# Graph attention and two-of-eight experts on one Trainium2 core: expert phase started with one tile, router table's work split

## The chip, the cores and the metric

The program runs on one core of one Trainium2 chip. The metric is the device time of one execution in microseconds (us); three executions of the kernel before are shown, and one more was taken with the hardware profiler. Engines are called as in the profile: PE is TensorE, PEld its weight loads, DVE is VectorE, ACT is ScalarE, POOL is GpSimd, SP is SyncE.

## The reference, cut to what matters

```python
def ref(x, adj, W, a, gate_w, gate_b, W1, b1, W2, b2):   # x: 64 graphs x 128 nodes x 128, f32
    # 1. graph attention on the normalised rows, added to x
    h = layernorm(x); Wh = h @ W
    e = leaky_relu((Wh @ a1)[:, :, None] + (Wh @ a2)[:, None, :], 0.2)
    x = x + softmax(where(adj > 0, e, -9e15), axis=2) @ Wh
    # 2. router: two of eight experts for each of the 8192 rows
    xf = layernorm(x).reshape(-1, 128)
    top2_vals, top2_idx = top_k(softmax(xf @ gate_w + gate_b), 2)
    # 3. experts 128 -> 256 -> 128, weighted sum, added to x
    for e in range(8):
        y = gelu(xf @ W1[e] + b1[e], approximate=False) @ W2[e] + b2[e]
        out += cw[:, e] * y           # cw: top2_vals at top2_idx, else 0
    return x + out
```

## The kernel before, in words

**Attention phase.** The 64 graphs are worked in eight groups of eight (`GB`). For each group PE projects, scores and attends, ACT does the exponentials and copies, DVE adds the result to x in `rows`, computes the layernorm's statistics and the router, and gives each row one of 28 classes (`NC`), one for each pair of experts. Counts of classes, summed on PE (`count_ranks`) and copied by ACT (`copy_rank`), give each row its place in a list sorted by class (`slots`, `sum_slots`, `store_slots`). POOL writes the rows to that place in HBM, one indirect DMA for each graph (`sort_rows`, L360). The last two groups are sorted at the end, eight DMAs each.

**Table.** After the last group DVE builds the unit table (L959 to L1038). A tile is 128 sorted rows, a unit is one tile with one of its experts; there are 64 tiles (`NT`) and up to 155 units (`NU`), two units to a word of the table. First come constants (L960 to L974: `slot_no`, `unit_no`, `expert_no`, `value_cols`, `bounds`, `lower`, `member`), then a running sum over the classes (`cum`), then `find_rows(c)` for c = 0 to 3 (L986 to L998): four instructions over 16 tiles each, which give in `row_of` the HBM row from which each place of a tile is read. The rest finds which expert has which tile (`here`, `used`, `place_in`, `units`), PE sums it up (L1205 to L1212), and the words land in `table`. Each instruction there waits for the one before through the semaphore `table_step`, by its count.

**Expert phase.** POOL loads tile q by an indirect DMA (`load_tile`, L390); for every 16th it waits for the `find_rows` of these 16 (`rows_known`), and it runs up to 24 tiles ahead (`XR`). The first load waits for all sorted rows. From tile 22 on, loads alternate with stores (`store_tile`, L396), which wait for combines. ACT normalises a tile into `xn` (`normalise`, L556; four buffers), PE transposes it (`turn`, L1224; two places in `q_ps`), ACT copies it back into `xnT` (`copy_xnT`, L561). For a unit PE then does `up` (L1235, two times 128 columns in f32, two passes each), ACT does Gelu with bias (`gelu`, L547, for both units of a pair when both are done), PE does `down` (L1254 for the bias row, L1256), DVE adds the weighted result to `rows` (`combine`, L1055). The unit's first-layer weights are copied by DVE into one of seven buffers (`copy_weights`, L1042), six units ahead (`AHEAD`).

The order on each engine is written out by hand. PE turns tiles 0, 1 and 2, waits for the table, reads two words (`load_word`), does `up` 0 and 1, and then for each pair j: turn j + 3, `up` of pair j + 1, word j + 2, `down` of pair j. ACT normalises tiles 0 to 4 with the copies of tiles 0 to 2 between, and then after each pair's Gelu copies one tile and normalises one. DVE reads four words, copies the weights of units 0 to 5, and then for each unit n: weights of unit n + 6, (for even n) a word, combine n. So the `up` of a pair waits for weights that DVE copies behind the first combine of an earlier pair:

```python
            for n in range(NU):
                if n + AHEAD < NU:
                    copy_weights(n + AHEAD, expert_in(words[(n + AHEAD) // 2], n % 2))
                if n % 2 == 0 and n + 2 + AHEAD < NU:
                    words.append(load_word((n + 2 + AHEAD) // 2))
                combine(n, words[n // 2])
```

Of the kernel before, what the change touches and what calls it, by code (L numbers as in the profile page):

```python
# [15 lines left out]
E = 8  # L16
# [34 lines left out]
def build(nc, x, adj, W, a, gate_w, gate_b, W1, b1, W2, b2, out, sorted_rows):  # L51
# [7 lines left out]
    with ExitStack() as ctx:  # L59
# [117 lines left out]
        hid = sb("hid", [P, HR, HC, P])  # L177

# [44 lines left out]
        table_step = sem("table_step")  # L223
        table_done = sem("table_done")
# [187 lines left out]
        def _(act):  # L412
# [127 lines left out]
            copy_rank(NG - 1)  # L540

# [34 lines left out]
        @block.vector  # L576
        def _(dve):
# [308 lines left out]
            for i in range(NG):  # L886
# [23 lines left out]
                if i == 0:  # L910
# [16 lines left out]
                    nc.vector.tensor_copy(experts[64:65, :, B2C:WCOLS], b2_raw[64:65, :, :]).then_inc(b2_step, 1)  # L927
            slots(NG - 2)
# [19 lines left out]
            pair_chosen(NG - 1)  # L948
            slots(NG - 1)
# [6 lines left out]
            def table_wait(n):  # L956
                dve.wait_ge(table_step, n)

            nc.vector.tensor_tensor(cum[:, 0, :], base, region[:, :], ALU.subtract)  # L959
            nc.vector.tensor_copy(slot_no[:, :], slot_i[:, :])  # L960
            nc.vector.tensor_copy(unit_no[:, :], unit_i[:, :])
            nc.vector.tensor_scalar(expert_no[:, :], place[:, :], -1.0, float(E), ALU.mult, ALU.add)
            nc.vector.tensor_scalar(value_cols[:, 0, E:E + 1], part[:, :], 1.0, None, ALU.add)
            nc.vector.tensor_scalar(value_cols[:, 1, E:E + 1], part[:, :], float(E), float(E), ALU.mult, ALU.add)
            nc.vector.tensor_scalar(bounds[:, 0:1], part[:, :], float(P), None, ALU.mult)
            nc.vector.tensor_scalar(bounds[:, 1:2], part[:, :], float(P), float(P), ALU.mult, ALU.add).then_inc(table_step, 1)
            table_wait(1)
            nc.vector.tensor_scalar(value_cols[:, 0, 0:E], expert_no[:, :], float(TF), None, ALU.mult)
            nc.vector.tensor_copy(value_cols[:, 1, 0:E], expert_no[:, :])
            nc.vector.tensor_tensor(lower[:, :, :], expert_no[:, None, :].broadcast_to([P, E, E]),  # L970
                                    expert_no[:, :, None].broadcast_to([P, E, E]), ALU.is_lt)
            for k in range(2):
                nc.vector.tensor_tensor(member[:, k, :, :], pair[:, None, k, :].broadcast_to([P, E, NC]),
                                        expert_no[:, :, None].broadcast_to([P, E, NC]), ALU.is_equal)  # L974
            nc.vector.tensor_scalar(skip[:, :], cum[:, 0, :], -1.0, float(REGION), ALU.mult, ALU.add).then_inc(table_step, 1)
            k = 0
            for step in (1, 2, 4, 8, 16):
                table_wait(2 + k)
# [5 lines left out]
            table_wait(7)  # L984

            def find_rows(c):  # L986
                if c >= 1:
# [3 lines left out]
                                        after[:, None, :].broadcast_to([P, 16, NC]), ALU.is_ge).then_inc(table_step, 1)  # L991
                table_wait(3 * c + 8)
                nc.vector.tensor_tensor(passed[:, :, :], passed[:, :, :], skip[:, None, :].broadcast_to([P, 16, NC]),
                                        ALU.mult).then_inc(table_step, 1)
                table_wait(3 * c + 9)
                nc.vector.tensor_reduce(row_f[:, :], passed[:, :, :], AX_X, ALU.add).then_inc(table_step, 1)
                table_wait(3 * c + 10)
# [74 lines left out]
        def _(pe):  # L1072
# [228 lines left out]
```

## Time and profile before

| what | value |
|---|---|
| runs shown, without the profiler | 375.03, 377.21, 374.33 us; median 375.03 |
| profiled execution | 378.29 us, of which 376.0 us from first to last instruction (the span) |
| mean granted TensorE clock in it | 0.845 of full speed |
| busy over the span | PE 288.2, PEld 258.2, DVE 226.8, ACT 213.6, POOL 223.7 us |
| DMA | 24.42 MB, 65 GB/s on the mean |

All times inside an execution count from its first instruction. "Busy" is time in instructions; PE's are pipelined and their ends are modelled. A row of the timeline has start, duration, engine, line, operation and tiles; rows that follow each other closely are merged and counted (x8). In brackets stands how long the engine had been idle before and what released it; "issue" means that the engine waited for nothing that the profile shows. The granted clock is a share of 2.4 GHz: 1.00 is 2.4 GHz, 0.50 is 1.2 GHz.

### The profile page before, as it was taken

What the parts mean: (1) busy time and instruction counts of PE and PEld (TensorE: products, weight loads), DVE (VectorE), ACT (ScalarE), POOL (GpSimd) and SP (SyncE); (2) the same over time, 40 slices, a digit from 0 to 9 for tenths busy, and PEclk for the clock granted to TensorE, in tenths of its full rate; (3) what the DMA queues carried; (4) which work ended last, traced back from release to release, by engine and by line L of the source; (5) the groups of instructions that cost most, each with busy time, mean ns of one, the idle gap of its engine ahead of it and who ended that gap; (6) DMA issues with size and microseconds to landing.
All of it is one profiled execution on the core that took longest, in us unless ns stands there. A gap on an engine that the chain in (4) does not pass through costs nothing.

```text
span 376.0 us, 8451 instructions
## 1 busy us (share of the span) xinstructions
PE 288.2 (77%) x2109; PEld 258.2 (69%) x2117; DVE 226.8 (60%) x962; ACT 213.6 (57%) x670; POOL 223.7 (59%) x249
## 2 busy tenths in 40 slices
PE   7488878878769694222027999999999999999990
PEld 4256657756656474211026999999999999999980
DVE  4132987887975859866950555555565555555540
ACT  3337277755744544000007888888888888856540
POOL 5710330128676374887767760677777777777772
PEclk9958698898985658855556999999999999999996
DMA  7960400351301010111111210111212111111110
GB/s 202 310 168 2 113 0 18 96 153 55 103 32 38 31 38 30 48 51 55 53 46 54 62 56 2 40 54 55 62 52 58 58 54 59 52 58 50 51 58 21
DMA packets 26706, 24.42 MB, mean 65 GB/s; under 512 B 3987, under 2 KB 23587, under 8 KB 26662
## 3 DMA queue, kind: packets, MB, share of 16 engines
q0 software_dynamic: 6144, 13.32, 11.2%
q1 hardware_dynamic: 20518, 10.58, 10.7%
q8 instruction: 20, 0.33, 0.4%
q14 instruction: 24, 0.20, 0.2%
HBM read 15.14 MB, written 8.75 MB: 64 GB/s over the span
## 4 chain that ended last, share of the span: by engine, by line
PE 52%; POOL 21%; DVE 11%; issue 9%; DMA 2%; ACT 2%; POOLq 0%; DVEq 0%; ACTq 0%
PE at_ps L1256 20%; PE wh_ps L1235 19%; POOL sorted_rows L360 13%; POOL rstd L369 4%; PE wh_ps L1115 3%; PE at_ps L1254 2%; PE q_ps L1224 2%; DVE rows L640 2%; DVE bn L660 1%; DVE bn L668 1%; ACT wh L441 1%; DVE lrelu L613 1%; PE at_ps L1162 1%; PE q_ps L1103 1%; DMA xnT<-in_x 1%
## 5 line engine op out<-in xcount | busy, mean ns | idle before, releaser
L547 ACT ACTIVATE hid<-wh_ps,unit_w 128x128 f32<-128x128 f32 x310 | 88.4, 368 | 28.3 <-PE wh_ps L1235 28.0
L1055 DVE SCALAR_TENSOR_TENSOR rows<-at_ps,rows 128x128 f32 x155 | 54.4, 351 | 81.6 <-PE at_ps L1256 58.5
L1256 PE MATMUL at_ps<-experts,hid 128*128 x620 | 94.3, 287 | 0.0
L360 POOL DMA_INDIRECT sorted_rows<-rows,pos x64 | 64.0, 1001 | 38.2 <-DVE pos L807 20.9
L1235 PE MATMUL wh_ps<-xnT,unit_w 128*128 x620 | 83.7, 279 | 0.9 <-ACT xnT L561 0.9
L1256 PEld LDWEIGHTS at_ps<-experts,hid 128*128 128x128 f32 x620 | 81.7, 192 | 1.9
L396 POOL DMA_INDIRECT out_x<-rows x64 | 62.4, 974 | 32.5 <-DVE rows L1055 21.3
L1235 PEld LDWEIGHTS wh_ps<-xnT,unit_w 128*128 128x128 f32 x620 | 77.0, 195 | 1.1 <-issue 1.1
L390 POOL DMA_INDIRECT rows<-sorted_rows,row_of x64 | 61.2, 956 | 20.8 <-issue 16.8
L1042 DVE COPY unit_w<-experts 128x258 f32 x155 | 48.1, 313 | 1.8 <-issue 1.8
L556 ACT ACTIVATE xn<-rows 128x128 f32<-128x128 f32 x64 | 31.0, 484 | 25.3 <-DMA rows<-sorted_rows,row_of 25.2
L1254 PE MATMUL at_ps<-experts,ones_bf 65*128 x155 | 34.8, 224 | 0.0
L369 POOL TENSOR_TENSOR rstd<-stat,minus_half 128x16 f32<-128x16 f32 (+1 forms) x8 | 18.8, 2345 | 25.9 <-DVE stat L687 25.9
L1115 PE MATMUL wh_ps<-w_ext,xT 128*128 128x146 f32 x128 | 22.9, 346 | 10.0 <-ACT xT L424 10.0
L1115 PEld LDWEIGHTS wh_ps<-w_ext,xT 128*128 128x128 f32 x128 | 21.3, 238 | 11.8 <-issue 9.4
L1162 PE MATMUL at_ps<-wh,probsT 128*128 128x139 f32 x128 | 23.9, 358 | 0.3 <-ACT probsT L476 0.2
L1162 PEld LDWEIGHTS at_ps<-wh,probsT 128*128 128x128 f32 x128 | 22.7, 260 | 1.8 <-issue 1.1
L312 POOL TENSOR_TENSOR rstd_start<-stat_start,minus_half 128x8 f32<-128x8 f32 x4 | 7.0, 1750 | 27.1 <-DVE stat_start L595 27.1
L1224 PE MATMUL q_ps<-ident,xn 128*128 128x128 f32 x64 | 18.2, 284 | 5.2 <-ACT xn L556 4.1
L467 ACT ACTIVATE probs<-lrelu,less_max 128x128 f32<-128x128 f32 x64 | 19.5, 386 | 2.3 <-DVE less_max L618 2.3
L640 DVE SCALAR_TENSOR_TENSOR rows<-at_ps,rowinv,xnT 128x128 f32<-128x128 f32 x64 | 20.5, 345 | 0.4
L561 ACT ACTIVATE xnT<-q_ps 128x128 f32<-128x128 f32 x64 | 17.7, 276 | 5.2 <-PE q_ps L1224 0.2
(189 smaller groups left out, 401.1 us busy)
## 6 DMA issues: line engine op xcount, KB each, us to landing
xnT<-in_x SPq DMA_DIRECT2D x8, 512.0 KB, 4.6
adj_sb<-in_adj SPq DMA_DIRECT2D x8, 512.0 KB, 5.3
experts<-in_L_ffn_W SPq DMA_DIRECT2D x1, 1024.0 KB, 6.8
experts<-in_L_ffn_W SPq DMA_DIRECT2D x2, 512.0 KB, 8.2
sorted_rows<-rows,pos POOLq DMA_INDIRECT x64, 2.3
rows<-sorted_rows,row_of POOLq DMA_INDIRECT x64, 2.5
out_x<-rows POOLq DMA_INDIRECT x64, 2.3
w_raw<-in_L_gnn_W SPq DMA_DIRECT2D x1, 64.0 KB, 3.3
```

The lines of the kernel that those rows point to most:

```text
L360: nc.gpsimd.indirect_dma_start(out=sorted_rows, out_offset=bass.IndirectOffsetOnAxis(ap=pos[:, t:t + 1], axis=0), in_=rows[:, t + 1, 0:ROW ...
L369: nc.gpsimd.tensor_tensor(rstd[:, i % 2, 0:w], stat[:, 5, 0:w], minus_half[:, 0:w], ALU.pow)\
L390: nc.gpsimd.indirect_dma_start(out=rows[:, q + 1, 0:ROW].bitcast(I32), out_offset=None, in_=sorted_rows.bitcast(I32), in_offset=bass.Indir ...
L396: nc.gpsimd.indirect_dma_start(out=out_v, out_offset=bass.IndirectOffsetOnAxis(ap=rows[:, q + 1, TOK:TOK + 1].bitcast(I32), axis=0), in_=r ...
L547: last = nc.scalar.activation(hid[:, n % HR, c, :], of_unit(wh_ps, n, HC * P)[:, c * P:(c + 1) * P], ACT.Gelu, bias=unit_w[:, n % WR, B1 + ...
L1042: nc.vector.tensor_copy(unit_w[:, n % WR, :], experts[:, bass.ds(e, 1), 0:W2C]).then_inc(weights_ready, 1)
L1055: nc.vector.scalar_tensor_tensor(out=o, in0=of_unit(at_ps, n, P), scalar=rows_flat[:, bass.ds(at + e + CW, 1)], in1=o, op0=ALU.mult, op1=A ...
L1115: last = nc.tensor.matmul(dst[:, o * WE:(o + 1) * WE], xT[:, k, :], w_ext[:, :], start=True, stop=True)
L1162: last = nc.tensor.matmul(dst[:, o * (WK + 1):(o + 1) * (WK + 1)], probsT[:, k, :], wh[:, g % WB, k, :], start=True, stop=True)
L1235: last = nc.tensor.matmul(of_unit(wh_ps, n, HC * P)[:, c * P:(c + 1) * P], unit_w[:, n % WR, c * P:(c + 1) * P], xnT_flat[:, bass.ds(at, P ...
L1254: nc.tensor.matmul(of_unit(at_ps, n, P), ones_bf[0:65, 0:P], b2_rows, start=True, stop=False)
L1256: last = nc.tensor.matmul(of_unit(at_ps, n, P), hid[:, n % HR, c, :], experts[:, bass.ds(e, 1), W2C + c * P:W2C + (c + 1) * P], start=Fals ...
```

## The change

The change has five parts. (1) PE turns tile 0 alone before the first `up`; tiles 1 to 5 are turned behind the `up` of the first pairs, and from tile 6 on as before. ACT follows: two tiles before the first Gelu, tiles 2 to 7 in the pauses of the first pairs. (2) ACT does a Gelu of one column after its last router work, so that Gelu's table is loaded there. (3) The constants of the table, and the addition of the two halves of `member`, go ahead of `slots(NG - 1)`. (4) Only `find_rows(0)` is done in the table; the others are done in the expert loop at n = 4, 20 and 36, ahead of that unit's weight copy, with a semaphore of their own (`row_step`). (5) DVE reads the first words one at a time, each ahead of its two weight copies. The counts of `table_step` are renumbered.

```diff
@@ ACT
             copy_rank(NG - 1)
+            nc.scalar.activation(gelu_first[:, :], half_col[:, :], ACT.Gelu)
...
-            for q in range(5):
+            for q in range(2):
                 normalise(q)
-                if q >= 2:
-                    copy_xnT(q - 2)
+                copy_xnT(q)
             for n in range(NU):
                 gelu(n)
-                if n % 2 == 1:
+                if n == 1:
+                    normalise(2)
+                    copy_xnT(2)
+                    normalise(3)
+                elif n == 3:
+                    copy_xnT(3)
+                    normalise(4)
+                    normalise(5)
+                elif n == 5:
+                    copy_xnT(4)
+                    copy_xnT(5)
+                    normalise(6)
+                    normalise(7)
+                elif n % 2 == 1:
                     if n // 2 + 3 < NT:
                         copy_xnT(n // 2 + 3)
                     if n // 2 + 5 < NT:
@@ DVE
+            def table_constants():
+                nc.vector.tensor_copy(slot_no[:, :], slot_i[:, :])
+                nc.vector.tensor_copy(unit_no[:, :], unit_i[:, :])
...
+                last.then_inc(table_step, 1)
+                table_wait(2)
+                nc.vector.tensor_tensor(member[:, 0, :, :], member[:, 0, :, :], member[:, 1, :, :], ALU.add).then_inc(table_step, 1)
...
             pair_chosen(NG - 1)
+            table_constants()
             slots(NG - 1)
             sum_slots(NG - 1)
             store_slots(NG - 1)
...
             def find_rows(c):
                 if c >= 1:
                     dve.wait_ge(rows_known, c)
                 at = slot_no[:, 16 * c:16 * c + 16]
                 nc.vector.tensor_tensor(passed[:, :, :], at[:, :, None].broadcast_to([P, 16, NC]),
-                                        after[:, None, :].broadcast_to([P, 16, NC]), ALU.is_ge).then_inc(table_step, 1)
-                table_wait(3 * c + 8)
+                                        after[:, None, :].broadcast_to([P, 16, NC]), ALU.is_ge).then_inc(row_step, 1)
+                dve.wait_ge(row_step, 3 * c + 1)
...
-            for c in range(4):
-                find_rows(c)
+            find_rows(0)
...
-            words = [load_word(j) for j in range(AHEAD // 2 + 1)]
-            for n in range(AHEAD):
-                copy_weights(n, expert_in(words[n // 2], n % 2))
+            words = []
+            for j in range(AHEAD // 2):
+                words.append(load_word(j))
+                copy_weights(2 * j, expert_in(words[j], 0))
+                copy_weights(2 * j + 1, expert_in(words[j], 1))
+            words.append(load_word(AHEAD // 2))
             for n in range(NU):
+                if n in (4, 20, 36):
+                    find_rows(n // 16 + 1)
                 if n + AHEAD < NU:
                     copy_weights(n + AHEAD, expert_in(words[(n + AHEAD) // 2], n % 2))
@@ PE
-                if 2 <= q < 5:
+                if 2 <= q < 6:
                     pe.wait_ge(xnT_ready, q - 1)
...
-                    if n < 6 or n // 2 + 2 >= NT:
+                    if n < 8 or n // 2 + 2 >= NT:
                         pe.wait_ge(xnT_ready, min(n // 2 + 1, NT))
...
-            for q in range(3):
-                turn(q)
+            turn(0)
             pe.wait_ge(table_ready, 1)
-            words = [load_word(j) for j in range(2)]
+            words = [load_word(0)]
             up(0, words[0])
             up(1, words[0])
+            turn(1)
+            words.append(load_word(1))
             for j in range((NU + 1) // 2):
                 n = 2 * j
-                if j + 3 < NT:
+                if 3 <= j and j + 3 < NT:
                     turn(j + 3)
                 for k in range(2, 4):
                     if n + k < NU:
                         up(n + k, words[j + 1])
+                if j < 2:
+                    turn(j + 2)
+                elif j == 2:
+                    turn(4)
+                    turn(5)
                 if n + 4 < NU:
                     words.append(load_word(j + 2))
                 for k in range(2):
```

## Rows read from the trace of the kernel before

**Rows 1.** Windows: us, busy of PE, PEld, DVE, ACT, POOL (instructions), clock, DMA.
```profile
193.80:204.00 10.20, 4.18 (x16) 3.34 (x17) 2.16 (x9) 4.59 (x11) 7.64 (x8) 0.50 0.18 49
```

**Rows 2.** The chain that ended last, where the sort ends.
```profile
191.31 2.44 DMA sorted_rows<-rows,pos
```

**Rows 3.** Timeline, DVE at the end of the router and in the table.
```profile
174.17 0.39 DVE L798 TENSOR_TENSOR slot<-rank,chosen 128x224 f32<-128x224 f32 x1 [2.77 <-ACT rank L487]
...
176.17 0.69 DVE L973 TENSOR_TENSOR member<-pair,expert_no 128x224 f32<-128x224 f32 x2
...
180.59 0.62 DVE L990 TENSOR_TENSOR passed<-slot_no,cum 128x448 f32<-128x448 f32 x1
...
182.77 0.62 DVE L990 TENSOR_TENSOR passed<-slot_no,cum 128x448 f32<-128x448 f32 x1
...
190.00 1.56 DVE L1031 TENSOR_TENSOR units<-unit_no,unit_at 128x1280 bf16<-128x1280 f32 x1
...
194.08 0.23 DVE L1037 SCALAR_TENSOR_TENSOR table<-wh_ps,odd_units 1x80 int32<-1x80 f32 x1
```

**Rows 4.** Timeline, POOL: three of the sort's last scatters.
```profile
183.01 1.22 POOL L360 DMA_INDIRECT sorted_rows<-rows,pos  x1 [0.30 <-issue]
...
190.04 0.96 POOL L360 DMA_INDIRECT sorted_rows<-rows,pos  x1 [0.30 <-issue]
...
191.31 1.09 POOL L360 DMA_INDIRECT sorted_rows<-rows,pos  x1 [0.30 <-issue]
```

**Rows 5.** Timeline, all engines, start of the expert phase.
```profile
196.15 1.70 DVE L1042 COPY unit_w<-experts 128x258 f32 x7 [1.83 <-issue]
196.58 0.95 POOL L390 DMA_INDIRECT rows<-sorted_rows,row_of  x1 [0.30 <-issue]
196.61 0.49 ACT L556 ACTIVATE xn<-rows 128x128 f32<-128x128 f32 x1 [22.48 <-DMA rows<-sorted_rows,row_of]
...
197.16 0.47 PE L1224 MATMUL q_ps<-ident,xn 128*128 128x128 f32 x1 [3.38 <-ACT xn L556]
...
201.20 1.78 PEld L1235 LDWEIGHTS wh_ps<-xnT,unit_w 128*128 128x128 f32 x8 [1.15 <-issue]
...
202.35 1.28 ACT L547 ACT_TABLE_LOAD   x1
...
203.65 1.14 ACT L547 ACTIVATE hid<-wh_ps,unit_w 128x128 f32<-128x128 f32 x4
...
204.66 0.29 ACT L561 ACTIVATE xnT<-q_ps 128x128 f32<-128x128 f32 x1
204.81 0.52 ACT L556 ACTIVATE xn<-rows 128x128 f32<-128x128 f32 x1
204.98 0.10 PEld L1254 LDWEIGHTS at_ps<-experts,ones_bf 65*128 65x128 bf16 x1
...
205.20 1.16 ACT L547 ACTIVATE hid<-wh_ps,unit_w 128x128 f32<-128x128 f32 x4
```

**Rows 6.** Windows of a quarter us, columns as in rows 1: the clock's rise.
```profile
204.75:205.00 0.25, 0.25 (x4) 0.15 (x2) 0.00 (x0) 0.25 (x3) 0.25 (x1) 0.90 0.15 51
```

**Rows 7.** Timeline, DVE and PEld in the steady loop.
```profile
209.32 0.29 DVE L1042 COPY unit_w<-experts 128x258 f32 x1
...
209.89 0.35 DVE L1055 SCALAR_TENSOR_TENSOR rows<-at_ps,rows 128x128 f32 x1 [0.28 <-issue]
...
210.53 0.97 PEld L1235 LDWEIGHTS wh_ps<-xnT,unit_w 128*128 128x128 f32 x8
...
211.17 0.35 DVE L1055 SCALAR_TENSOR_TENSOR rows<-at_ps,rows 128x128 f32 x1 [0.73 <-PE at_ps L1256]
...
212.65 0.97 PEld L1235 LDWEIGHTS wh_ps<-xnT,unit_w 128*128 128x128 f32 x8
...
220.84 0.35 DVE L1055 SCALAR_TENSOR_TENSOR rows<-at_ps,rows 128x128 f32 x1 [0.57 <-PE at_ps L1256]
...
221.89 0.35 DVE L1055 SCALAR_TENSOR_TENSOR rows<-at_ps,rows 128x128 f32 x1 [0.37 <-issue]
```

More of the change, by code:

```diff
@@ L177, in build @@
         hid = sb("hid", [P, HR, HC, P])
+        gelu_first = sb("gelu_first", [P, 1])
         consts = sem("consts")
@@ L223, in build @@
         table_step = sem("table_step")
+        row_step = sem("row_step")
         table_done = sem("table_done")
@@ L927, in _, with table_wait @@
                     nc.vector.tensor_copy(experts[64:65, :, B2C:WCOLS], b2_raw[64:65, :, :]).then_inc(b2_step, 1)
+            def table_wait(n):
+                dve.wait_ge(table_step, n)
+            def table_constants():
+                nc.vector.tensor_copy(slot_no[:, :], slot_i[:, :])
+                nc.vector.tensor_copy(unit_no[:, :], unit_i[:, :])
+                nc.vector.tensor_scalar(expert_no[:, :], place[:, :], -1.0, float(E), ALU.mult, ALU.add)
+                nc.vector.tensor_scalar(value_cols[:, 0, E:E + 1], part[:, :], 1.0, None, ALU.add)
+                nc.vector.tensor_scalar(value_cols[:, 1, E:E + 1], part[:, :], float(E), float(E), ALU.mult, ALU.add)
+                nc.vector.tensor_scalar(bounds[:, 0:1], part[:, :], float(P), None, ALU.mult)
+                nc.vector.tensor_scalar(bounds[:, 1:2], part[:, :], float(P), float(P), ALU.mult, ALU.add).then_inc(table_step, 1)
+                table_wait(1)
+                nc.vector.tensor_scalar(value_cols[:, 0, 0:E], expert_no[:, :], float(TF), None, ALU.mult)
+                nc.vector.tensor_copy(value_cols[:, 1, 0:E], expert_no[:, :])
+                nc.vector.tensor_tensor(lower[:, :, :], expert_no[:, None, :].broadcast_to([P, E, E]),
+                                        expert_no[:, :, None].broadcast_to([P, E, E]), ALU.is_lt)
+                for k in range(2):
+                    last = nc.vector.tensor_tensor(member[:, k, :, :], pair[:, None, k, :].broadcast_to([P, E, NC]),
+                                                   expert_no[:, :, None].broadcast_to([P, E, NC]), ALU.is_equal)
+                last.then_inc(table_step, 1)
+                table_wait(2)
+                nc.vector.tensor_tensor(member[:, 0, :, :], member[:, 0, :, :], member[:, 1, :, :], ALU.add).then_inc(table_step, 1)
             slots(NG - 2)
@@ L954, in _ @@
             base = rank[:, (NG - 1) % 2, GB, :]
[L956 to L974, printed above, removed]
+            nc.vector.tensor_tensor(cum[:, 0, :], base, region[:, :], ALU.subtract).then_inc(table_step, 1)
+            table_wait(4)
             nc.vector.tensor_scalar(skip[:, :], cum[:, 0, :], -1.0, float(REGION), ALU.mult, ALU.add).then_inc(table_step, 1)
@@ L983, in _ @@
             after = cum[:, k % 2, :]
-            table_wait(7)
+            table_wait(10)
             def find_rows(c):
@@ L995, in find_rows @@
-                table_wait(3 * c + 9)
-                nc.vector.tensor_reduce(row_f[:, :], passed[:, :, :], AX_X, ALU.add).then_inc(table_step, 1)
-                table_wait(3 * c + 10)
+                                        ALU.mult).then_inc(row_step, 1)
+                dve.wait_ge(row_step, 3 * c + 2)
+                nc.vector.tensor_reduce(row_f[:, :], passed[:, :, :], AX_X, ALU.add).then_inc(row_step, 1)
+                dve.wait_ge(row_step, 3 * c + 3)
                 nc.vector.tensor_tensor(row_of[:, 16 * c:16 * c + 16], at, row_f[:, :], ALU.add).then_inc(rows_known, 1)
-            for c in range(4):
-                find_rows(c)
+            find_rows(0)
@@ L1002, in _ @@
             nc.vector.tensor_tensor(before[:, :], after, skip[:, :], ALU.add)
-            nc.vector.tensor_scalar(until[:, :], after, bounds[:, 1:2], None, ALU.min)
-            nc.vector.tensor_tensor(member[:, 0, :, :], member[:, 0, :, :], member[:, 1, :, :], ALU.add)\
-                .then_inc(table_step, 1)
-            table_wait(20)
+            nc.vector.tensor_scalar(until[:, :], after, bounds[:, 1:2], None, ALU.min).then_inc(table_step, 1)
+            table_wait(11)
             nc.vector.tensor_scalar(before[:, :], before[:, :], -float(REGION), bounds[:, 0:1], ALU.add, ALU.max)\
@@ L1008, in _ @@
                 .then_inc(table_step, 1)
-            table_wait(21)
+            table_wait(12)
             nc.vector.tensor_tensor(here[:, :], before[:, :], until[:, :], ALU.is_lt).then_inc(table_step, 1)
-            table_wait(22)
+            table_wait(13)
             nc.vector.tensor_tensor(here_e[:, :, :], member[:, 0, :, :], here[:, None, :].broadcast_to([P, E, NC]), ALU.mult)\
                 .then_inc(table_step, 1)
-            table_wait(23)
+            table_wait(14)
             nc.vector.tensor_reduce(used[:, :], here_e[:, :, :], AX_X, ALU.max).then_inc(table_step, 1)
-            table_wait(24)
+            table_wait(15)
@@ L1029, in _ @@
                 .then_inc(table_step, 1)
-            table_wait(29)
+            table_wait(20)
             nc.vector.tensor_tensor(units[:, :, :], unit_no[:, None, :].broadcast_to([P, E, UP]),
```

15 lines of the change are left out of this document (7 added, 8 removed).

## The prediction, made before the changed kernel ran

> **What bounds the kernel now.** I read the windows by stage first, then the chain, then the timeline around the start of the expert phase, then its steady loop. From 164 us on POOL issues the sort's row scatters one after another, and DVE builds the unit table beside them. The last scatter lands at 191.31 + 2.44 = 193.75 [rows 2], and only then may the first tile be loaded back. TensorE is busy 4.18 of the 10.20 us up to 204 and has its low granted clock, 0.50, 1.2 GHz [rows 1]. The table is done at 194.31 [rows 3], but TensorE asks for it only after three turns, so the first `up` begins at 201.20, and ScalarE's first use of the normaliser stands at 196.61 after an idle time of 22.48 [rows 5]. From there TensorE has no pause: a pair of units takes 212.65 - 210.53 = 2.12 us [rows 7], until the tail. So a change can give time between 193.75 and the moment at which the loop runs without pause, and every later pause of TensorE is lost for good. As yardstick I take the `up` of pair 5 (units 10 and 11), whose weight load stands at 212.65.
>
> **Table constants, later rows, Gelu table: nothing on the path by themselves.** The constants go into the wait for the last ranks, where DVE idles 2.77 us before 174.17 [rows 3]. What stood between that multiplication and the first membership comparison is 2.0 us, of which some 0.8 us are the slot sum and store, left in place. With the two comparisons (0.69) and the addition (0.4) the moved part is about 2.1 us: it fits, with 0.6 us to spare. Past that it would delay the last slots; POOL asks for these only some 11 us before the end of its last scatter at 192.4 (eight of 1.26 to 1.5 us), at 181. Three of the four row searches leave too: one is 182.77 - 180.59 = 2.18 us, so 6.5 us, and the table comes about 8.3 us earlier, at 186. Nothing waits for that: the weights were ready at 197.9 for an `up` at 201.2. The added Gelu of one column lies in ScalarE's 22.48 us. The 1.28 us of table load at 202.35 was itself hidden: Gelu ended at 203.65 + 1.14 = 204.79, while TensorE was in `up` until about then, and `down` came 0.19 us later [rows 5]. In the new order it would have been in the way, so its removal is a condition of the next part and no term of its own.
>
> **The sort's end moves, by -0.6 to +0.5 us.** A scatter takes 0.96 us on POOL, but one that begins while DVE multiplies or compares two tensors is held: the one at 183.01 (0.38 before the comparison of 182.77 ended) took 1.22, that at 191.31 took 1.09, 0.13 more, as the unit comparison ended only at 191.56, while the one at 190.04, 0.04 us behind the start of that 1.56 us comparison, was not held [rows 3, 4]. In all, five scatters (183.01 and 191.31 among them) lost 1.1 us. In the new order three searches are gone from there; the first begins 1.5 us sooner for the constants gone, at 180.59 - 2.18 - 1.5 = 176.9, with its multiplication right behind its comparison of 0.62, at 177.6 to 178.2, and the unit comparison comes at 190.0 - 6.5 - 1.5 - 0.3 = 181.7 and lasts to 183.2. Scatters are 1.265 us apart (190.04 to 191.31), so counted back ten from 191.31, less what four of them lost, one begins at 177.7: held, about 0.4 us; the next begin at 179.4, 180.6 and 181.9, and the last falls 0.2 us into the unit comparison and loses 1.25. Sum 1.65, the end 0.5 later than now. Were the first not held, a scatter would slip past at 181.5 and 0.4 would be lost in all: 0.6 to 0.7 earlier. The difference hangs on 0.05 us; I take +0.5, of which +0.3 is left at the yardstick, since the lost time is at the low clock.
>
> The seven weight copies come into the sort as well, at 187 to 189. They were beside POOL before: seven in 1.70 us from 196.15, and the load at 196.58 took 0.95 [rows 5], so I charge nothing. The Trainium skill, page "SBUF — State Buffer", section "Who interferes with whom", says that a copy can take the port pair that DVE shares with GpSimd, and that whichever begins first blocks the other. By it those copies could hold one or two scatters for up to 0.3 us each; the row shows none held.
>
> **The start with one tile: 0.4 us at the yardstick, not 2.8.** I set the timeline from [rows 5], landing unmoved. Tile 0 is normalised at 196.61 (0.49), turned at 197.16 (0.47), copied by 197.95; with 0.4 us of register work, as part of the 1.15 us of issue before 201.20 shows, `up` 0 and 1 begin at 198.4: 2.8 us earlier. At 1.2 GHz they take 1.9 us. Then what was prepared ahead comes in series: turn 1 at 200.25, its copy until 200.95, registers, `up` 2 and 3 at 201.35. TensorE has paused 0.9 us. Gelu 0 and 1 run 200.95 to 202.1; turn 2 comes at 203.2, `down` 0 and 1 from 203.4. I let the clock rise at 204.8 as before [rows 6]; TensorE is then without pause since 201.35, formerly since 201.20. `down` ends at 205.1, `up` 4 and 5 at 206.0, turn 3, `down` 2 and 3 at 207.2, `up` 6 and 7 at 208.1, turns 4 and 5 at 208.3. ScalarE has meanwhile to catch up two tiles: copy 206.3, normalise 206.45 and 206.85 (0.39 each to the next, as 204.81 to 205.20), Gelu 207.25 to 208.4, so `down` 4 begins at 208.6: pause 0.3. The next pair the same: two copies from 208.55, two normalisations, Gelu 209.65 to 210.8, `down` 6 at 211.0: pause 0.25. `up` 10 can begin at 212.2 instead of 212.65. Of 2.8 us, 1.45 went in pauses and some 0.95 in passes at half clock.
>
> **The searches in the loop: 2.4 us, and 0.55 more at the yardstick.** A search at n = 4, 20 and 36 stands on DVE ahead of a weight copy and a combine, its four instructions each waiting for the one before: about 2.1 us in which nothing else of DVE goes. What gives way to it: DVE waits little for TensorE. Combines usually come 211.17 - 209.89 = 1.28 apart across a pair's border; once, after a late one at 220.84, the next came 1.05 later, with "issue" as reason and not TensorE [rows 7]: this is DVE's own pace, so it has 0.23 us a pair in hand, although it shows 0.73 as idle. And the copy needed by the `up` at 210.53 ended at 209.32 + 0.29 = 209.61; with 0.2 us from release to weight load, as at 204.79 to 204.98, 0.7 us are in hand there. So TensorE pauses 2.1 - 0.23 - 0.7 = 1.2 us at a search in the steady loop, and as it is busy for the rest, it never gets this back: 2.4 us for n = 20 and 36; DVE regains its lead in some four pairs, and eight lie between. At n = 4 the start's own pauses lie beside it: combine 2 at 207.9 and 3 at 208.7, search 209.0 to 211.1, copy 10, combine 4 at 212.0, copy 11 until 212.5, `up` 10 at 212.75, 0.1 later than before. The bounds of a search are 0 (all of it within 0.73 + 0.7 and a DVE that gets ahead) and 2.2 (nothing in hand); I take 1.2. The rows come in time: POOL loads at 1.25 us a tile, tile 16 at about 214, and its search ends at 211.
>
> **Sum.** Yardstick +0.1, sort +0.3, two searches +2.4: +2.8 us on a span of 376.0, so 378.8, and 381.1 with the 2.3 us around the span of the profiled run (378.29). That run stands 3.26 over the median shown; on 375.03 the sum is 377.8.
>
> **Rivals.**
> (1) The clock rises later. TensorE's early work is in two pieces now. If the rise came only at about 208, TensorE's work takes some 1.8 times as long until then (eight weight loads 1.78 instead of 0.97 us [rows 5, 7]); by the same timeline `up` 10 begins at 214.35, 1.6 us later: 379.4. For it: the second piece begins up to 0.7 us later than 201.20, and the rise came 3.6 us after that. Against it: the first piece is work too.
> (2) The clock rises earlier, at about 202, 3.6 us after the first `up`: then `up` 10 begins at 211.55 and the time is 376.5. Against it: the 0.9 us pause.
> (3) The other side: the searches cost nothing, since weights are copied six units ahead and DVE shows 0.73 us idle a pair. What decides is whether DVE's lateness at TensorE's wait stays under 0.7 us. Then the start's 0.45 remains, with the sort 0.6 earlier 1.0: 374.0 to 375. Against it is the row at 221.89. Faster by more than that needs an early clock besides: 372.8.
> (4) The weight copies hold two of the sort's scatters, each by a copy's 1.70 / 7 = 0.24 us, 0.5 in all: 378.3. The row at 196.58 speaks against it. By the rule of the page named above it would be so.
>
> **Chances.** Forecast 0.50, (1) 0.22, (2) 0.08, (3) 0.15, (4) 0.05. 1% (3.75 us) is what a measurement here can tell from no change. Slower by more takes 378.8: nearly all of (1), a fifth of the forecast and some of (4): 0.30. Faster by more, under 371.3, needs (2) and (3) together and a saving I don't see: 0.05. The rest, 0.65, lies within. The range takes (3) with the late sort, (2) and (1), and leaves the ends: 374.5 to 380.6; the forecast's own is 376.8 to 378.8.
>
> **What would show it.** First `up` near 198.4 to 198.9 and no table load behind it; a pause of about 0.9 us before `up` 2; Gelu as releaser of `down` 4 and 6; pauses of about 1.2 us of TensorE with DVE's weight copies as releaser at two places about 17 us apart, each behind a search; table word at 186; one scatter of over 2 us at 182. Wrong I am if TensorE has no pause behind the searches, or if its clock is up before 204.

## The result, and the profile after

The changed kernel takes 380.49 us (median of 6 runs, 378.38 to 381.31) beside 375.33 for the kernel before (6 runs, 373.94 to 377.97): ratio 1.0129, 95% interval 1.0094 to 1.0164, so 4.8 us (3.5 to 6.2) slower. The forecast was 2.8 us slower: the sign is right, the time lies in the range (380.49 beside an upper end of 380.6), and the size is too small by more than the measurement's uncertainty. The time lies outside the forecast's own 376.8 to 378.8 and above the 379.4 of rival (1); that the stated range still holds it, with 0.1 us to spare, is in part luck.

The two profiled spans, 376.5 and 376.0 us, hide this. The attention phase, which but for the constants moved into its waits does the same work in both, was 4.2 us quicker in the profiled execution of after: the last slots multiplication starts at 169.95 there and at 174.17 before [rows 3]. That point varies from 169.9 to 174.2 over the executions traced for this study, two of the kernel before among them (174.17 and, with unread multiplications behind it, 170.42). So every time below counts from the start of that multiplication, called T0. From T0 to the end of the span: 201.83 us before, 206.54 after, 4.71 more.

The table below follows that. Its term for the sort comes from searches_before_loop less start_only, that for the start from start_only less before, that of the first search from after less searches_before_loop (experiments below), each at the yardstick, the `up` of pair 5. Each entry is a difference of single executions.

| term, us | forecast | traces |
|---|---|---|
| start with one tile, with its clock | -0.45 | +0.32 (38.80 - 38.48) |
| sort held | +0.3 | +1.05 (39.85 - 38.80) |
| first search (n = 4) | +0.55 | +0.83 (40.68 - 39.85) |
| two searches, n = 20 and 36 | +2.4 | +2.65 (45.03 - 42.38 from `up` 10 to `up` 50) |
| after `up` 50 | 0 | -0.14 |
| sum | +2.8 | +4.71 |

The timeline of after, DVE and POOL in the sort and the table (start, us, engine, line, operation; in brackets the idle time before and its releaser), answers to [rows 3, 4]:

```profile
168.09 0.69 DVE L960 TENSOR_TENSOR member<-pair,expert_no 128x224 f32<-128x224 f32 x2
168.43 1.17 POOL L362 DMA_INDIRECT sorted_rows<-rows,pos  x1 [0.30 <-issue]
...
169.95 0.39 DVE L813 TENSOR_TENSOR slot<-rank,chosen 128x224 f32<-128x224 f32 x1 [0.76 <-ACT rank L489]
...
173.69 1.17 POOL L362 DMA_INDIRECT sorted_rows<-rows,pos  x1 [0.30 <-issue]
...
176.43 0.96 POOL L362 DMA_INDIRECT sorted_rows<-rows,pos  x1 [0.30 <-issue]
177.50 1.49 DVE L1050 TENSOR_TENSOR units<-unit_no,unit_at 128x1280 bf16<-128x1280 f32 x1
177.69 2.13 POOL L362 DMA_INDIRECT sorted_rows<-rows,pos  x1 [0.30 <-issue]
...
181.51 0.23 DVE L1056 SCALAR_TENSOR_TENSOR table<-wh_ps,odd_units 1x80 int32<-1x80 f32 x1
182.65 1.01 POOL L362 DMA_INDIRECT sorted_rows<-rows,pos  x1 [0.30 <-issue]
183.97 1.07 POOL L362 DMA_INDIRECT sorted_rows<-rows,pos  x1 [0.30 <-issue]
```

The constants fit into the wait: of 2.77 us of idle time before the slots, 0.76 are left. But the scatter at 168.43, which began under their membership comparisons (168.09 to 168.78), took 1.17 us. The table word is done 11.8 us after T0 instead of 20.1. And one scatter behind T0 takes 2.13 us: it began 0.19 behind the start of the units comparison and ended 0.83 behind that one's end.

The same timeline at the start of the expert phase, all engines, answers to [rows 5, 7]:

```profile
193.23 0.49 ACT L559 ACTIVATE xn<-rows 128x128 f32<-128x128 f32 x1 [21.79 <-DMA rows<-sorted_rows,row_of]
193.77 0.48 PE L1248 MATMUL q_ps<-ident,xn 128*128 128x128 f32 x1 [12.57 <-ACT xn L559]
194.96 1.78 PEld L1259 LDWEIGHTS wh_ps<-xnT,unit_w 128*128 128x128 f32 x8 [1.00 <-issue]
197.46 1.13 ACT L550 ACTIVATE hid<-wh_ps,unit_w 128x128 f32<-128x128 f32 x4
197.94 1.78 PEld L1259 LDWEIGHTS wh_ps<-xnT,unit_w 128*128 128x128 f32 x8 [1.09 <-issue]
...
205.08 1.12 ACT L550 ACTIVATE hid<-wh_ps,unit_w 128x128 f32<-128x128 f32 x4
...
206.39 0.10 PEld L1278 LDWEIGHTS at_ps<-experts,ones_bf 65*128 65x128 bf16 x1 [0.30 <-issue]
...
210.63 0.97 PEld L1259 LDWEIGHTS wh_ps<-xnT,unit_w 128*128 128x128 f32 x8 [0.68 <-issue]
210.64 1.15 PE L1259 MATMUL wh_ps<-xnT,unit_w 128*128 x8 [0.45 <-DVE unit_w L1061]
```

No table load stands there, and the first `up` comes 25.0 us after T0, not 27.0. The second piece comes 2.98 later, and before `up` 10 TensorE waits 0.45 for a weight copy, behind the first search.

The windows of a quarter us around the clock's rise (columns as in rows 1) answer to [rows 6]:

```profile
203.50:203.75 0.25, 0.25 (x3) 0.25 (x3) 0.05 (x1) 0.00 (x0) 0.25 (x1) 0.50 0.47 142
203.75:204.00 0.25, 0.25 (x5) 0.24 (x4) 0.25 (x2) 0.00 (x0) 0.25 (x1) 0.92 0.41 125
```

The granted clock goes from 0.50 to 1.00 at 203.8, 33.8 us after T0 (the second window still holds a little of the low level); before, it was 30.6 (204.81 - 174.17). It rose 3.2 us later in the work, although the work began 2.0 us sooner.

The second search in the loop (n = 20), in the timeline of DVE, PEld and PE:

```profile
225.08 0.62 DVE L1012 TENSOR_TENSOR passed<-slot_no,cum 128x448 f32<-128x448 f32 x1
225.45 0.97 PEld L1259 LDWEIGHTS wh_ps<-xnT,unit_w 128*128 128x128 f32 x8
227.04 0.17 DVE L1020 TENSOR_TENSOR row_of<-slot_no,row_f 128x16 int32<-128x16 f32 x1
227.20 0.29 DVE L1061 COPY unit_w<-experts 128x258 f32 x1
228.09 0.35 DVE L1074 SCALAR_TENSOR_TENSOR rows<-at_ps,rows 128x128 f32 x1 [0.59 <-PE at_ps L1280]
228.36 0.28 DVE L1061 COPY unit_w<-experts 128x258 f32 x1
228.91 0.97 PEld L1259 LDWEIGHTS wh_ps<-xnT,unit_w 128*128 128x128 f32 x8 [1.31 <-issue]
228.92 1.15 PE L1259 MATMUL wh_ps<-xnT,unit_w 128*128 x8 [1.07 <-DVE unit_w L1061]
```

The search holds DVE from 225.08 to 227.21. The copy that the next `up` needs comes only at 228.36, and that `up` starts 3.46 us behind the one before instead of 2.12: 1.34 lost. A pause of 1.07 stands behind the search at n = 36 too. The page's row for this multiplication (idle time before it, and what ended most of that) shows the same in sum; before, it had 0.9 us, released by ScalarE:

```profile
L1259 PE MATMUL wh_ps<-xnT,unit_w 128*128 x620 | 85.1, 281 | 4.0 <-DVE unit_w L1061 2.6
```

### The profile page after: what moved, and what is told of

The parts are those of the page before. It is cut to its first block, busy times and chain, and to the rows that moved or that the text cites. A ratio compares the mean times of both kernels' runs of the same rounds, so it can differ in the third digit from the quotient of the medians.

```text
span 376.5 us, 8454 instructions
## 1 busy us (share of the span) xinstructions
PE 289.9 (77%) x2109; PEld 259.5 (69%) x2117; DVE 226.7 (60%) x962; ACT 213.0 (57%) x671; POOL 225.2 (60%) x249
## 4 chain that ended last, share of the span: by engine, by line
PE 50%; POOL 18%; DVE 16%; issue 9%; DMA 2%; ACT 2%; DVEq 1%; POOLq 0%; ACTq 0%
PE at_ps L1280 19%; PE wh_ps L1259 18%; POOL sorted_rows L362 11%; POOL rstd L371 4%; PE wh_ps L1139 2%; PE at_ps L1278 2%; DVE rows L655 2%; PE q_ps L1248 2%; DVE bn L675 1%; DVE bn L683 1%; ACT wh L443 1%; DVE lrelu L628 1%; PE q_ps L1127 1%; DMA xnT<-in_x 1%; DVEq L1074 1%
## 5 line engine op out<-in xcount | busy, mean ns | idle before, releaser
L550 ACT ACTIVATE hid<-wh_ps,unit_w 128x128 f32<-128x128 f32 x310 | 88.4, 368 | 31.2 <-PE wh_ps L1259 30.9
L1280 PE MATMUL at_ps<-experts,hid 128*128 x620 | 95.3, 289 | 0.0
L1259 PE MATMUL wh_ps<-xnT,unit_w 128*128 x620 | 85.1, 281 | 4.0 <-DVE unit_w L1061 2.6
L362 POOL DMA_INDIRECT sorted_rows<-rows,pos x64 | 65.4, 1022 | 34.0 <-issue 17.0
L398 POOL DMA_INDIRECT out_x<-rows x64 | 62.6, 978 | 36.1 <-DVE rows L1074 24.8
L1280 PEld LDWEIGHTS at_ps<-experts,hid 128*128 128x128 f32 x620 | 82.6, 194 | 2.0
L1259 PEld LDWEIGHTS wh_ps<-xnT,unit_w 128*128 128x128 f32 x620 | 77.8, 197 | 5.4 <-issue 5.4
L1139 PE MATMUL wh_ps<-w_ext,xT 128*128 128x146 f32 x128 | 21.4, 329 | 8.1 <-ACT xT L426 8.1
L1139 PEld LDWEIGHTS wh_ps<-w_ext,xT 128*128 128x128 f32 x128 | 19.7, 223 | 9.9 <-issue 7.5
L1186 PE MATMUL at_ps<-wh,probsT 128*128 128x139 f32 x128 | 25.2, 372 | 0.2 <-ACT probsT L478 0.2
L1186 PEld LDWEIGHTS at_ps<-wh,probsT 128*128 128x128 f32 x128 | 24.1, 274 | 1.5 <-issue 0.9
L564 ACT ACTIVATE xnT<-q_ps 128x128 f32<-128x128 f32 x64 | 17.7, 278 | 11.2 <-PE q_ps L1248 6.5
```

The source lines that it names most:

```text
L362: nc.gpsimd.indirect_dma_start(out=sorted_rows, out_offset=bass.IndirectOffsetOnAxis(ap=pos[:, t:t + 1], axis=0), in_=rows[:, t + 1, 0:ROW ...
L398: nc.gpsimd.indirect_dma_start(out=out_v, out_offset=bass.IndirectOffsetOnAxis(ap=rows[:, q + 1, TOK:TOK + 1].bitcast(I32), axis=0), in_=r ...
L550: last = nc.scalar.activation(hid[:, n % HR, c, :], of_unit(wh_ps, n, HC * P)[:, c * P:(c + 1) * P], ACT.Gelu, bias=unit_w[:, n % WR, B1 + ...
L1139: last = nc.tensor.matmul(dst[:, o * WE:(o + 1) * WE], xT[:, k, :], w_ext[:, :], start=True, stop=True)
L1186: last = nc.tensor.matmul(dst[:, o * (WK + 1):(o + 1) * (WK + 1)], probsT[:, k, :], wh[:, g % WB, k, :], start=True, stop=True)
L1259: last = nc.tensor.matmul(of_unit(wh_ps, n, HC * P)[:, c * P:(c + 1) * P], unit_w[:, n % WR, c * P:(c + 1) * P], xnT_flat[:, bass.ds(at, P ...
```

## The experiments

Each kernel was timed in five rounds against the kernel before. Ratios are to that, with a 95% interval; 0.0010 is 0.38 us. The kernel before had a median of 375.4 us beside searches_in_table, searches_before_loop, start_with_five and start_only, 377.2 beside search_by_quarters, units_in_four, warm_clock and before_warm, and 377.0 beside the other three. So kernels are compared by their ratios, not by their medians.

**The searches.** Theory: the searches in the loop carry nearly all of the loss. Rivals: they are hidden and the start or the sort carries it.

searches_in_table, on the changed kernel:

```diff
-            find_rows(0)
+            for c in range(4):
+                find_rows(c)
...
-                if n in (4, 20, 36):
-                    find_rows(n // 16 + 1)
```

> The changed kernel with all four row searches in the table again, all else as changed. Times are counted from the start of the last slot multiplication (before: unit 10's up at 38.48, unit 50's at 80.86, end at 201.83; changed: 40.68, 85.71, 206.54). Theory A (each search in the loop makes TensorE pause and costs 1.33 us, the first about 0.5): unit 10 to unit 50 takes 42.4 as before, no pause over 0.5 us behind unit 4, the end comes 2.6 to 3.2 us earlier than in the changed kernel, about 377.3 us where the kernel before has 375.3. Theory B (the loss comes from the start in pieces and its late clock, the pauses only take the place of other waiting): unit 10 to 50 stays near 45, about 380 us.

Measured: 376.58 us, 1.0021 (0.9985 to 1.0056). No pause is left in the loop, and from `up` 10 to `up` 50 pass 42.38 us, as before. `up` 10 still comes 1.41 later after T0 than before, so start and sort did cost something in this execution.

searches_before_loop: the three behind the table, in the wait for the first tile:

```diff
             words.append(load_word(AHEAD // 2))
+            dve.wait_ge(xn_ready, 1)
+            for c in range(1, 4):
+                find_rows(c)
             for n in range(NU):
-                if n in (4, 20, 36):
-                    find_rows(n // 16 + 1)
```

> The changed kernel with searches 1 to 3 moved out of the loop into DVE's idle time ahead of it, behind the first normalised tile. Theory A: no pause in the loop, unit 10 to 50 in 42.4 us, the sort's end as in the changed kernel (18.9 us after the last slot multiplication), about 377.3 us; the searches may hold two or three tile loads by up to 0.5 us each, which have over a tile's time in hand. Theory B: about 380 us.

Measured: 375.41 us, 0.9989 (0.9958 to 1.0020): the whole loss is gone. In the page's row for the multiplication no idle time is left with a weight copy as releaser (the 1.4 us are the new start's two pauses), and the timeline of POOL's tile loads shows what the searches now collide with:

```profile
L1260 PE MATMUL wh_ps<-xnT,unit_w 128*128 x620 | 84.8, 281 | 1.4 <-ACT xnT L564 1.4
```

```profile
193.40 0.95 POOL L392 DMA_INDIRECT rows<-sorted_rows,row_of  x1 [0.30 <-issue]
194.66 1.40 POOL L392 DMA_INDIRECT rows<-sorted_rows,row_of  x1 [0.30 <-issue]
196.36 1.21 POOL L392 DMA_INDIRECT rows<-sorted_rows,row_of  x1 [0.30 <-issue]
```

Loads of 1.40, 1.21 and (at 199.12) 1.29 instead of 0.95: held, with no price that shows (`up` 10 to `up` 50 take 42.37 us).

start_with_five: the old order of the start, with the searches left in the loop. PE's and ScalarE's lists:

```diff
-            turn(0)
+            for q in range(3):
+                turn(q)
...
-            words = [load_word(0)]
+            words = [load_word(j) for j in range(2)]
             up(0, words[0])
             up(1, words[0])
-            turn(1)
-            words.append(load_word(1))
...
-            for q in range(2):
+            for q in range(5):
                 normalise(q)
-                copy_xnT(q)
+                if q >= 2:
+                    copy_xnT(q - 2)
...
```

> The changed kernel with the old order of the start on TensorE and ScalarE (three turns ahead, five tiles normalised), searches still in the loop. Theory A: first up 27.0 to 27.9 us after the last slot multiplication, unit 10 to 50 in 45.0 us as in the changed kernel, and 1.2 us lost at the first search too: 3.6 to 4.5 us over the kernel before, 379 to 380 us. Theory B: the loss goes with the start, 375 to 376 us.

Measured: 379.25 us, 1.0094 (1.0055 to 1.0133). The loss stays with the old start; three pauses of 1.08, 1.07 and 1.07 us stand behind the three searches. So the searches carry it, whatever the start. The clock rose 31.2 us after T0 here, 2.7 earlier than in the changed kernel.

search_by_quarters: one instruction of a search in each pair, instead of four in a row:

```diff
-                if n in (4, 20, 36):
-                    find_rows(n // 16 + 1)
+                for c in range(1, 4):
+                    place_of = n - 16 * c + 12
+                    if place_of in (0, 2, 4, 6):
+                        find_rows(c, (place_of // 2,))
```

> The changed kernel with each of the three searches in the loop dealt out over four pairs, one instruction a pair (n = 4, 6, 8, 10 and so on). Times from the last slot multiplication. Theory A (TensorE pauses only where DVE's delay passes what DVE has in hand, 0.23 us a pair and 0.7 us ahead of TensorE's wait): 0.62 us an instruction makes a delay of some 0.4 us a pair, so at the second or third instruction of a search the 0.7 are used up and a small pause of up to 0.5 us a search is left; unit 10 to 50 in 42.4 to 43.5 us instead of 45.0, about 375.5 to 376.5 us. Theory A2 (the cost is the DVE time as such, wherever it stands): 45.0 again, 379 to 380 us.

Measured: 376.33 us, 0.9989 (0.9960 to 1.0017). In the timeline of DVE and PEld the same work lies in the loop with no pause at all:

```profile
228.74 0.62 DVE L1017 TENSOR_TENSOR passed<-passed,skip 128x448 f32<-128x448 f32 x1
229.12 0.97 PEld L1265 LDWEIGHTS wh_ps<-xnT,unit_w 128*128 128x128 f32 x8
229.27 0.29 DVE L1065 COPY unit_w<-experts 128x258 f32 x1
230.86 0.61 DVE L1021 TENSOR_REDUCE row_f<-passed 128x16 f32<-128x448 f32 x1
231.24 0.97 PEld L1265 LDWEIGHTS wh_ps<-xnT,unit_w 128*128 128x128 f32 x8
231.38 0.28 DVE L1065 COPY unit_w<-experts 128x258 f32 x1
233.36 0.97 PEld L1265 LDWEIGHTS wh_ps<-xnT,unit_w 128*128 128x128 f32 x8
```

The weight loads stay 2.12 apart. A piece takes 0.53 us from its start to that of the next copy (228.74 to 229.27, 230.86 to 231.38), as that copy does not wait for its end; in a row the same instructions are 0.65 apart. Three such pieces and a short one are some 1.7 us, over four pairs with 0.23 each and 0.7 once in hand, 1.6. So it is not DVE's total that costs in the loop, but 2.1 us in one place.

**The start alone.** start_only: the kernel before with the one-tile start and the added Gelu; constants and searches stay in their old places. On TensorE:

```diff
-            for q in range(3):
-                turn(q)
+            turn(0)
             pe.wait_ge(table_ready, 1)
-            words = [load_word(j) for j in range(2)]
+            words = [load_word(0)]
             up(0, words[0])
             up(1, words[0])
+            turn(1)
+            words.append(load_word(1))
...
```

> The kernel before with the one-tile start and the early Gelu table alone; table and searches as before. Theory A: first up about 24.2 us after the last slot multiplication (27.04 before), unit 10 at 37.9 to 39.7 depending on when the clock rises (38.48 before), unit 10 to 50 in 42.4 us: between 0.6 us faster and 1.2 us slower than before. Theory B: it carries most of the loss, 378 us or more.

Measured: 376.07 us, 1.0008 (0.9971 to 1.0046): no change. The first `up` comes 3.0 us sooner (24.07 after T0, not 27.04), `up` 10 0.32 us later; the clock rose at 32.4, not 30.6. The 2.8 us that a reader might expect of it are given back before `up` 10.

**The held scatter.** units_in_four: searches_before_loop, and the units comparison in four pieces, so that a scatter waits for a piece only:

```diff
-            nc.vector.tensor_tensor(units[:, :, :], unit_no[:, None, :].broadcast_to([P, E, UP]),
-                                    unit_at[:, :, None].broadcast_to([P, E, UP]), ALU.is_equal).then_inc(table_step, 1)
+            for e in range(0, E, 2):
+                last = nc.vector.tensor_tensor(units[:, e:e + 2, :], unit_no[:, None, :].broadcast_to([P, 2, UP]),
+                                               unit_at[:, e:e + 2, None].broadcast_to([P, 2, UP]), ALU.is_equal)
+            last.then_inc(table_step, 1)
```

> The kernel with the searches ahead of the loop, and the unit comparison of 1.5 us cut into four of two experts each. Theory P (a scatter that begins inside a DVE instruction with two tensors from SBUF waits until that instruction ends): the scatter that took 2.13 us takes at most 1.4, the scatters of this stretch lose 0.6 to 1.1 us in all instead of 1.77, the sort ends 17.8 to 18.3 us after the last slot multiplication instead of 18.87, and the first up comes 0.6 to 1 us earlier; about 0.3 to 0.8 us of it is left at the end. Rival: the delay follows from something else beside the table (number of instructions, instruction loading), then the sort ends at 18.7 or later.

Measured: 373.58 us, 0.9926 (0.9899 to 0.9954): faster than both kernels. The timeline of DVE and POOL:

```profile
181.47 1.70 DVE L1051 TENSOR_TENSOR units<-unit_no,unit_at 128x320 bf16<-128x320 f32 x4
181.67 1.13 POOL L362 DMA_INDIRECT sorted_rows<-rows,pos  x1 [0.30 <-issue]
```

The scatter beside the comparison takes 1.13 instead of 2.13 us, the sort's last issue ends 17.7 us after T0 instead of 18.9, and the end comes 1.0 us earlier than in the trace of searches_before_loop (0.3 to 0.8 expected). The ratios differ by 0.0063, some 2.4 us.

five_and_four: units_in_four with the old start (the start's diff as in start_with_five). In its expectation, "such matmuls" are the unread multiplications of warm_and_four, below.

> The same without such matmuls and with the old start of three turns and five normalised tiles. It prices the one-tile start where nothing else is lost. Theory: first up 26.2 to 26.6 instead of 23.61, unit 10 at 36.9 to 38.5 against 38.37, as the clock rises 3.5 to 4.4 us after an unbroken start but later after one in pieces: between 1 us faster and no difference against units_in_four, ratio to before 0.990 to 0.994. Rival: the earlier first up is worth its 2.8 us, then it is 1.5 us or more slower than units_in_four, 0.997 or more.

Measured: 374.42 us, 0.9955 (0.9928 to 0.9983). The intervals of the two overlap, and the one trace of the old start is the shorter (201.05 us from T0 to the end, not 202.05). What the one-tile start is worth beside a good sort is not settled: the ratio lies between the theory's end, 0.994, and the rival's, 0.997, and its interval reaches both; only the trace speaks against the full 2.8 us.

**The clock.** Can it be brought up before the experts begin, and is it worth what the windows suggest? These four kernels add multiplications whose results nobody reads, to TensorE's waits around the table; the output is the same.

warm_clock, on searches_before_loop:

```diff
             last.then_inc(table_done, 1)
+            for _ in range(38):
+                nc.tensor.matmul(at_ps[:, 0, :], ones_bf[:, 0:P], ones_bf[:, :], start=True, stop=True)
```

> The kernel with the searches ahead of the loop, and 38 matmuls whose result nobody reads (128x512 into at_ps) on TensorE behind the table, up to the first turn, so that the clock stands high when the first up begins. Theory C (in the changed start 3.7 us are lost to the low clock and to what waits behind it): first up as before at 24.8 after the last slot multiplication, unit 10 at 36.1 to 36.8 instead of 39.85, end 3 to 3.7 us earlier: about 372 us. Rival C2 (ScalarE's order sets the pace of the start, the clock gives little): unit 10 at 38.5 or later, 374.5 us or more.

Measured: 375.68 us, 0.9985 (0.9958 to 1.0012): nothing won. The windows before, in and behind the pause:

```profile
190.00:192.00 2.00, 2.00 (x11) 0.90 (x10) 0.00 (x0) 0.00 (x0) 0.90 (x1) 1.00 0.20 71
...
195.00:197.00 2.00, 0.71 (x2) 0.43 (x3) 1.38 (x3) 1.26 (x3) 1.60 (x2) 0.64 0.25 71
197.00:199.00 2.00, 2.00 (x9) 1.65 (x9) 1.90 (x4) 0.00 (x0) 1.70 (x2) 0.50 0.12 36
```

The clock was up, but the unread work ended 2.9 us ahead of the first turn, and the clock was low again for the first `up` at 196.76: I had counted too few multiplications.

warm_more: the same with 50.

> As warm_clock, with 50 unread matmuls instead of 38: there they had ended 2.9 us before the first turn, and the clock was low again at the first up. Now they should reach up to the turn. Theory C: the clock is high at the first up, unit 10 begins at 36.1 to 37 after the last slot multiplication (39.85 with the searches ahead of the loop and no such matmuls, 39.69 with 38), end near 199.5 to 200.2. C2 (ScalarE's order sets the pace): 38.5 or later. If the matmuls delay the first turn, the first up comes up to 1.5 us later than 24.8 and both go up by that.

Measured: 373.77 us, 0.9926 (0.9893 to 0.9958). The windows of its start:

```profile
194.00:196.00 2.00, 1.16 (x8) 0.98 (x9) 1.88 (x4) 0.77 (x2) 1.70 (x2) 1.00 0.20 56
196.00:198.00 2.00, 1.30 (x8) 1.07 (x8) 1.90 (x4) 1.53 (x6) 1.39 (x3) 0.61 0.13 36
198.00:200.00 2.00, 2.00 (x11) 1.94 (x11) 1.86 (x5) 0.71 (x3) 1.70 (x2) 0.50 0.27 71
```

The first `up` runs at the high clock. After pauses of 0.82 and 0.80 us the clock falls at 196.5, as a third pause, of 0.70, has just begun, and rises again only 32.7 us after T0. `up` 10 comes 38.7 us after T0, where theory C had 36.1 to 37. So half of the aim was met in this execution.

warm_and_four: units_in_four, with 40 of them at the same place.

> The unit comparison cut in four, the searches ahead of the loop, and 40 unread matmuls up to the first turn. Theory C: first up 23.6 to 24.2, unit 10 at 35 to 36 instead of 38.37, end 2.4 to 3.3 us earlier than with the cut alone: some 1.4% under the kernel before. C2: unit 10 at 37.3 or later, about 0.8% under it.

Measured: 373.83 us, 0.9924 (0.9887 to 0.9961). The end of the unread work, by the pause before the first turn, and the windows:

```profile
193.24 0.33 PE L1253 MATMUL q_ps<-ident,xn 128*128 128x128 f32 x1 [1.80 <-ACT xn L559]
...
194.50:196.50 2.00, 1.30 (x11) 1.07 (x11) 1.86 (x4) 0.92 (x4) 1.70 (x2) 1.00 0.17 45
196.50:198.50 2.00, 1.70 (x13) 1.36 (x13) 1.86 (x5) 1.58 (x6) 1.39 (x3) 1.00 0.16 44
```

Here the clock held through pauses of 1.80, 0.71 and 0.70 us, and `up` 10 came 35.5 us after T0, not 38.4 as in units_in_four. That trace is 2.7 us shorter to the end, but the ratios are equal, where 1.4% under the kernel before was expected. Either the clock holds in some executions only, or the timed ones differ otherwise; one execution of each was traced, so this stays open.

before_warm: the kernel before with 50 ahead of the units' sums and 8 behind the table. Its first `up` waits for three turns besides, its first `down` for the load of Gelu's table.

> The kernel before with such matmuls too (50 ahead of the table's first matmul, 8 behind its last). Theory C: the old start waits for ScalarE's table load until 204.98 in the profile, so a high clock gives it little against a rise at 30.6: first up 26.8 to 27.0, unit 10 at 38.2 to 38.5 after the last slot multiplication, 0 to 0.3 us against its profile, and up to 1 us against its median, as other executions may have a later rise. Rival C3: it gains as much as the changed start, 2 us or more.

Measured: 376.16 us, 0.9999 (0.9971 to 1.0028). The clock was up between 192 and 194 (0.83), low again at the first `up`, and rose 32.5 us after T0. The last scatter landed 3.5 us after its issue began, not 2.4 as in [rows 2], and the first `up` came 28.1 and `up` 10 39.7 us after T0, both later than theory C had. No gain.

## Why the prediction was right in sign and too small in size

**Searches: mechanism right, size a little small.** The argument was that DVE has 0.23 us a pair and 0.7 once in hand, so a block of 2.1 us makes TensorE pause 1.2. Measured are 1.33 at each of n = 20 and 36, with the weight copy as releaser, and 0.83 for 0.55 at n = 4. Four kernels confirm it from both sides. Rival (3), searches that cost nothing, is out; the same instructions one to a pair are what costs nothing.

**Clock: the step that failed.** "I let the clock rise at 204.8 as before" (30.6 after T0) is wrong by the trace: 33.8. The rise was later with the one-tile start in all seven executions that had it and in which nothing kept the clock up to the first `up` (32.0 to 33.9 after T0) than in before, start_with_five and five_and_four (30.3 to 31.2); of the old starts only before_warm, whose last scatter landed about 1 us later, lies among them (32.5). Counted from the first `up`, it came 3.5 to 4.4 us behind it with the old start, 7.6 to 9.1 with the new one, 4.6 to 6.1 behind the second piece. In these executions TensorE's first piece bought nothing of the clock; "the first piece is work too" was the wrong reason. This is rival (1): its rise at 208 is, with T0 set equal, what the trace shows (203.8 + 4.2 = 208.0). What it cost is near the 1.6 us stated, by single traces: in start_only, where the rise came at 32.4, `up` 10 came 0.32 later instead of 0.45 earlier, 0.77 off; with the held sort and a rise at 33.7 (searches_before_loop) it came 1.37 later, where start and sort together were to make it 0.15 earlier, 1.52 off. The ratios, 1.0008 and 0.9989, show nothing of either.

**Sort: mechanism right, two small holds put at nothing.** The two holds were forecast as 0.4 and 1.25 and measured as 0.21 and 1.17. The moved constants, "nothing on the path by themselves", held one more scatter by 0.21 (at 168.43, and so in all ten kernels traced that have them there), and the weight copies two by 0.16 in all. Together 1.75, less the 1.1 lost before: the last issue ended 0.65 us later (0.5 forecast). Of this 0.3 was to be left at the yardstick; the difference of searches_before_loop and start_only is 1.05, but the clock rose at 33.7 in the one and at 32.4 in the other. In search_by_quarters, with the same sort and a rise at 32.4, `up` 10 comes 39.15 after T0, only 0.35 behind start_only. So most of the table's 1.05 goes with the clock, as far as single executions tell. Cutting the comparison shows that this scatter matters: 0.9926 (to 0.9954) beside 0.9989 (from 0.9958). Rival (4), weight copies that hold two scatters, has 0.05 and 0.11 us for it, the rows at 182.65 and 183.97: a third of what it took.

**Right as told:** constants in the wait; table word at 11.8 after T0 (186 was 11.8); no table load; pauses of 0.70 before `up` 2 (0.9) and 0.30 before `down` 4 (0.3), 0.19 behind the end of Gelu at 206.20, though its row says "issue". Near it: the first `up` 25.0 after T0 (24.2 to 24.7 forecast). The pause before `down` 6 was 0.07 and not 0.25; TensorE, longer at the low clock, reached it later.

**What the ratios leave open.** searches_before_loop has the new start and the held sort and is no slower than before, while its trace is 1.2 us longer from T0. By the ratios the searches are worth 4.1 to 5.3 us (after less searches_in_table and searches_before_loop), by the traces 3.3 to 3.5, each ratio good to about 1.3 us. So the searches are shown to be the bulk of the 4.8 us; how the last 1.3 us divide between clock, sort and searches rests on single traces.

## What to carry to other kernels

Work that fits an engine's idle share in sum can still stop the pipeline when it comes in one block: compare the block with the lead that the consumer has in hand, and cut it to the grain of the loop. An early start that leaves pauses is to be priced with the low clock, as long as the trace does not show the clock rising sooner. And before a comparison or multiplication is moved beside a queue of indirect transfers, count which of them will begin under it; four short instructions held a scatter 1.0 us less than one long one.

## What the runs showed of the hardware beyond this

An indirect scatter on POOL that began under a DVE comparison or multiplication of two SBUF tensors was held until that instruction had ended: 1.22 and 1.09 us before [rows 4], 1.17 and 2.13 in after, 1.13 when the comparison is in four, 0.96 undisturbed. The exception is the scatter at 190.04, which began 0.04 us behind the start of a comparison and took 0.96 [rows 4]. The Trainium skill, page "SBUF — State Buffer", section "Who interferes with whom", says that a DVE instruction with two SBUF inputs contends with a GpSimd instruction that reads SBUF; the trace agrees. The same section reports a probe in which tensor_tensor did not stall DMA, and infers that it leaves descriptor generation alone; for these scatters 2.13 beside 0.96 says that the issue as a whole is held, and the measurement decides.

And the granted clock at like pauses was not the same from one execution to the next: after unread multiplications it fell behind pauses of 0.82 and 0.80 us in warm_more and held through 1.80, 0.71 and 0.70 in warm_and_four.
